# A Strassen-form LoRA kernel: a new order of the units in batch 0, another order of the first loads, and dummy matmuls ahead of the data

### What is the reference?

```python
def reference(x, ids, W, A, B):          # x 8x512x2048, W 8x2048x2048, f32
    w = W[ids]                           # one adapter for each batch row
    x = x + einsum('bsi,boi->bso', x, w)
    Bx = einsum('bni,bri->bnr', x, B[ids])     # rank 16
    return x + einsum('bnr,bor->bno', Bx, A[ids])
```

### What was edited?

Batch 0 takes its units in a list of its own: P1 of tile 0, P1 of 1, P2 of 0, P1 of 2, P2 of 1, P1 of 3, then P5, P6, P4 of tiles 0 to 3, then the old order, with the two P2 left out of the second group. The form of P2 is made ahead of the loop; those of P5, P6, P4 move into the loop's first units. The slots of the weights follow a table, as a P1 weight now stays in its slot until the P5 of its tile is formed. SyncE reads the adapter number first; ScalarE's queue issues the first four x pieces. TensorE runs 14 dummy matmuls of 512 columns on a zeroed tile ahead of the first unit. The other batches keep their order. The core of the diff:

```diff
+WARM = 14
+FIRST_UNITS = ([(0, "P1"), (1, "P1"), (0, "P2"), (2, "P1"), (1, "P2"), (3, "P1")]
+               + [(j, kind) for j in range(4) for kind in ("P5", "P6", "P4")]
+               + [(j, kind) for j in range(4, OT) for kind in KINDS1]
+               + [(j, kind) for j in range(2) for kind in ("P7", "P3")]
+               + [(j, kind) for j in range(2, OT) for kind in KINDS2])
+FIRST_SLOTS = [0, 1, 2, 3, 4, 5, 6, 2, 4, 0, 6, 2, 1, 4, 0, 6, 3, 2, 1, 4, 5, 0]
+FREED_BY_ADD = {9: 6, 12: 9, 16: 12, 20: 15}
+FREED_BY_LOW = {7: 2, 8: 4, 10: 6, 11: 7, 13: 8, 14: 9, 15: 10, 17: 11, 18: 12, 19: 13, 21: 14}
+EYE_STEP = {0: -4, 1: -3, 3: 1, 5: 3, 7: 4, 10: 7}
...
 # SyncE, in the loop
-                    if u == 3 and first:
-                        sp.wait_ge(x_op_done, 12)
+                    if u == 9 and first:
+                        sp.wait_ge(x_op_done, X_FIRST["lo4", 1])
                         for quad in (A11, A21, A12, A22):
                             load_x(b, quad, 0)
...
 # SyncE, at the start
-            sp.dma_start(x_raw[A11][:, :], x_piece(0, A11, 0)).then_inc(first_x[0], 16)
-            sp.dma_start(x_raw[A12][:, :], x_piece(0, A11, 1)).then_inc(first_x[1], 16)
             first_id = adapter(0)
-            load_w(0, first_id)
-            load_w(1, first_id)
...
+            load_w(0, 0, first_id)
+            load_w(0, 1, first_id)
+            load_w(0, 2, first_id)
+            sp.dma_start(x_raw[A21], x_piece(0, A21, 0)).then_inc(first_x[4], 16)
+            sp.dma_start(x_raw[A22], x_piece(0, A22, 0)).then_inc(first_x[5], 16)
+            load_w(0, 3, first_id)
+            sp.dma_start(a21_second, x_piece(0, A21, 1)).then_inc(first_x[6], 16)
+            sp.dma_start(a22_second, x_piece(0, A22, 1)).then_inc(first_x[7], 16)
+            for u in range(4, AHEAD):
+                load_w(0, u, first_id)
...
 # ScalarE, at the start
+            load_first(x_raw[A11], A11, 0, first_x[0])
+            load_first(x_raw[A12], A11, 1, first_x[1])
             act.wait_ge(first_x[0], 16)
             split_form(0, 0, x_raw[A11])
-            split_w(0, 0)
+            load_first(a12_first[0], A12, 0, first_x[2])
+            load_first(a12_first[1], A12, 1, first_x[3])
             act.wait_ge(first_x[1], 16)
             split_form(0, 1, x_raw[A12])
+            split_w(0, 0)
             split_w(0, 1)
...
+            for i in range(2):
+                act.wait_ge(first_x[2 + i], 16)
+                split_form(1, i, a12_first[i])
...
 # VectorE, in the loop
+                    if first and u == 5:
+                        for i in range(2):
+                            dve.wait_ge(x_hi_ready, X_HI_FIRST["hi6", i])
+                            split_form(5, i, (x_raw[A11], x_raw[A12])[i])
...
+                    if first and u == 0:
+                        for i in range(2):
+                            dve.wait_ge(x_hi_ready, X_HI_FIRST["hi2", i])
+                            split_form(1, i, a12_first[i])
+                    if first and u == 1:
+                        add_eye(0, EYE_AT[0, 1])
+                        for i in (4, 5):
+                            dve.wait_ge(first_x[i], 16)
+                        sub(x_raw[A21], x_raw[A21], x_raw[A22]).then_inc(x_op_done, 1)
+                    if first and u == 2:
+                        for i in (6, 7):
+                            dve.wait_ge(first_x[i], 16)
+                        sub(a21_second, a21_second, a22_second).then_inc(x_op_done, 1)
+                        dve.wait_ge(x_hi_ready, X_HI_FIRST["hi5", 0])
+                        split_form(4, 0, x_raw[A21])
+                    if first and u == 3:
+                        dve.wait_ge(x_hi_ready, X_HI_FIRST["hi5", 1])
+                        split_form(4, 1, a21_second)
+                    if first and u == 4:
...
+                        add(x_raw[A11], x_raw[A11], x_raw[A21]).then_inc(x_op_done, 1)
...
+                        add(x_raw[A12], x_raw[A12], a21_second).then_inc(x_op_done, 1)
+                    if first and u == 6:
+                        for i in range(2):
+                            dve.wait_ge(x_hi_ready, X_HI_FIRST["hi4", i])
+                            split_form(3, i, (x_raw[A22], a22_second)[i])
...
 # VectorE, at the start
+            nc.vector.memset(t_parts[:, :].bitcast(f32), 0.0).then_inc(warm_ready, 1)
             dve.wait_ge(x_hi_ready, X_HI_FIRST["hi1", 0])
             split_form(0, 0, x_raw[A11])
             dve.wait_ge(eye_ready, 1)
             add_eye(0, 0)
-            split_w(0, 0)
             dve.wait_ge(x_hi_ready, X_HI_FIRST["hi1", 1])
             split_form(0, 1, x_raw[A12])
-            add_eye(0, 2)
-            form_w(0, 1)
...
+            split_w(0, 0)
+            add_eye(0, 1)
             all_rows(row)
...
 # TensorE, at the start
+            pe.wait_ge(warm_ready, 1)
+            for _ in range(WARM):
+                nc.tensor.matmul(tb[2][:, :], t_parts[:, :P], t_parts[:, :], start=True, stop=True)
```

More of the change, by code:

```diff
@@ new lines, with unit, place @@
+UNITS_OF = [(j, kind) for j in range(OT) for kind in KINDS1] + [(j, kind) for j in range(OT) for kind in KINDS2]
+FIRST_AT = {which: u for u, which in enumerate(FIRST_UNITS)}
+AT = {which: u for u, which in enumerate(UNITS_OF)}
+def unit(b, u):
+    b, u = b + u // UNITS, u % UNITS
+    return (FIRST_UNITS if b == 0 else UNITS_OF)[u]
+def place(b, j, kind):
+    return (FIRST_AT if b == 0 else AT)[j, kind]
+FIRST_SLOTS = [0, 1, 2, 3, 4, 5, 6, 2, 4, 0, 6, 2, 1, 4, 0, 6, 3, 2, 1, 4, 5, 0]
+SLOT_OF = FIRST_SLOTS + [0] * (BATCH * UNITS - len(FIRST_SLOTS))
@@ new lines, with slot, seeds @@
+for n in range(len(FIRST_SLOTS), BATCH * UNITS):
+    SLOT_OF[n] = SLOT_OF[n - WSLOTS]
+LOADS_OF = [SLOT_OF[:n + 1].count(slot) for n, slot in enumerate(SLOT_OF)]
+FREED_BY_ADD = {9: 6, 12: 9, 16: 12, 20: 15}
+FREED_BY_LOW = {7: 2, 8: 4, 10: 6, 11: 7, 13: 8, 14: 9, 15: 10, 17: 11, 18: 12, 19: 13, 21: 14}
+def slot(b, u):
+    return SLOT_OF[b * UNITS + u]
+EVICTS, SEEDS = 40, 16
+def seeds(b, u):
+    order = [n for n in range(UNITS) if unit(b, n)[1] in ("P2", "P3")]
+    return b * SEEDS + order.index(u) + 1
@@ L68, in w_form_numbers, with row_seeded, evicts @@
+def row_seeded(b, j):
+    return seeds(b, place(b, j, "P3"))
+def evicts(b, u):
+    j, kind = unit(b, u)
+    return b * EVICTS + {"P6": 3 * j + 1, "P5": 3 * j + 2, "P4": 3 * j + 3, "P7": 24 + 2 * j + 2}[kind]
+EYE_STEP = {0: -4, 1: -3, 3: 1, 5: 3, 7: 4, 10: 7}
+EYE_AT = {(0, step): u for u, step in EYE_STEP.items()}
+for n in range(BATCH * UNITS):
+    if n not in EYE_STEP and unit(0, n)[1] in EYE_KINDS:
+        EYE_AT[divmod(n - 4, UNITS)] = n % UNITS
 def w_form_numbers():
-    events = [(u - 4, 0, "eye", u) for u in range(2 * UNITS) if unit(u)[1] in EYE_KINDS]
@@ L71, in w_form_numbers, with w_form @@
-    events += [(u - 3, 1, "add", u) for u in range(2 * UNITS) if unit(u)[1] in ADD_KINDS]
-    return {(kind, u): n + 1 for n, (_, _, kind, u) in enumerate(sorted(events))}
+    units = range(BATCH * UNITS)
+    events = [(EYE_STEP.get(n, n - 4), 0, "eye", n) for n in units if unit(0, n)[1] in EYE_KINDS]
+    events += [(n - 3, 1, "add", n) for n in units if unit(0, n)[1] in ADD_KINDS]
+    return {(kind, n): i + 1 for i, (_, _, kind, n) in enumerate(sorted(events))}
 W_FORM = w_form_numbers()
+def w_form(b, u, kind):
+    return W_FORM[kind, b * UNITS + u]
@@ L79 @@
 X_HIS = {"hi2": 1, "hi7": 2, "hi3": 3, "hi1": 7, "hi5": 8, "hi4": 9, "hi6": 10}
[L80 to L83, removed]
+X_FIRST = {("lo1", 0): 1, ("lo1", 1): 2, ("lo2", 0): 3, ("lo2", 1): 4, ("s1", 0): 5, ("s1", 1): 6,
+           ("lo5", 0): 7, ("lo5", 1): 8, ("s2", 0): 9, ("s2", 1): 10, ("lo6", 0): 11, ("lo6", 1): 12,
+           ("lo4", 0): 13, ("lo4", 1): 14}
+for piece in range(2):
+    for n, name in enumerate(("s3", "lo7", "a22_a12", "s4", "lo3")):
+        X_FIRST[name, piece] = 14 + 5 * piece + n + 1
+X_HI_FIRST = {("hi1", 0): 1, ("hi1", 1): 2, ("hi2", 0): 3, ("hi2", 1): 4, ("hi5", 0): 5, ("hi5", 1): 6,
+              ("hi4", 0): 7, ("hi4", 1): 8, ("hi6", 0): 9, ("hi6", 1): 10,
+              ("hi7", 0): 11, ("hi3", 0): 12, ("hi7", 1): 13, ("hi3", 1): 14}
 def x_op(b, name, piece):
+    if b == 0 and X_OPS[name] <= 6:
+        return X_FIRST[name, piece]
     return 24 * b + 12 + X_OPS[name] + 6 * piece
 def x_hi_op(b, name, piece):
+    if b == 0 and X_HIS[name] <= 3:
+        return X_HI_FIRST[name, piece]
     return 14 * b + 8 + X_HIS[name] + (4 if X_HIS[name] > 6 else 3) * piece
@@ L132, in low_rank_chain @@
         ta = ps("ta", 2 * TOKENS)
-        first_x = [sem(f"first_x{i}") for i in range(6)]
+        first_x = [sem(f"first_x{i}") for i in range(8)]
         x_loaded = [sem(f"x_loaded{i}") for i in range(4)]
@@ L170, in w_landed @@
         def w_landed(b, u):
-            return 16 * (8 * b + u // WSLOTS + 1)
+            return 16 * LOADS_OF[b * UNITS + u]
         def kept_y(j, first=0, count=4):
@@ L205, in adapter, with load_w, w_slot_free @@
```

(139 more changed lines are left out.)

134 lines of the change are left out of this document (46 added, 88 removed).

### What does the profiler show before the change?

The page is one execution under the profiler, slowest core; times in us unless marked ns, Lnnn a source line. Parts: engine busy times, 40 slices in busy tenths (PEclk is TensorE's granted clock), DMA queues, the critical chain, the costliest instruction groups (busy, mean ns, idle before and its releaser), DMA issues.

```text
span 1428.3 us, 29138 instructions
## 1 busy us (share of the span) xinstructions
PE 1389.0 (97%) x11136; PEld 1368.2 (96%) x11136; DVE 1308.5 (92%) x1621; ACT 829.2 (58%) x1136; POOL 55.7 (4%) x67
## 2 busy tenths in 40 slices
PE   3999999999999999999999999999999999999995
PEld 3999999999999999999999999999999999999994
DVE  6899899999999899998899989998999998999774
ACT  3446655566555665557655566556665566555562
POOL 0000000000000000000000000000000000000001
PEclk8999999999999999999999999999999999999997
DMA  6777879998799986998879987899878998798833
GB/s 234 251 225 254 276 248 262 283 271 289 240 288 269 285 282 214 301 275 287 268 228 284 267 297 255 235 282 273 287 245 270 276 278 280 246 268 249 243 119 118
DMA packets 111402, 367.86 MB, mean 258 GB/s; under 512 B 11936, under 2 KB 25248, under 8 KB 111264
## 3 DMA queue, kind: packets, MB, share of 16 engines
q1 hardware_dynamic: 103200, 336.64, 69.4%
q0 software_dynamic: 8064, 29.36, 12.5%
HBM read 303.04 MB, written 62.91 MB: 256 GB/s over the span
## 4 chain that ended last, share of the span: by engine, by line
PE 45%; issue 41%; DMA 5%; DVE 2%; POOL 2%; ACT 1%; SPq 0%; POOLq 0%; ACTq 0%; DVEq 0%
PE tb L825 28%; PE tb L832 14%; DMA outT<-y 5%; PE bx L774 2%; POOL outT L532 1%; PE ta L787 1%; DVE w_lo L552 1%; ACT w_hi L336 1%; DVE form_lo L552 0%; DVE x_first L549 0%; POOL kept L544 0%; ACT form_hi L336 0%; ACT y L336 0%; ACT tb L336 0%; SPq L217 0%
## 5 line engine op out<-in xcount | busy, mean ns | idle before, releaser
L825 PE MATMUL tb<-form_hi,w_hi 128*128 128x256 f32 x3584 | 881.7, 284 | 18.5 <-ACT w_hi L336 11.9
L825 PE MATMUL tb<-form_lo,w_hi 128*128 128x256 f32 x3584 | 880.8, 283 | 0.0
L336 ACT ACTIVATE w_hi<-w_raw 128x1024 fp32r<-128x1024 f32 x448 | 474.0, 1058 | 491.7 <-PE tb L825 420.1
L825 PEld LDWEIGHTS tb<-form_hi,w_hi 128*128 128x128 f32 x3584 | 688.5, 192 | 24.8 <-ACT w_hi L336 10.5
L825 PEld LDWEIGHTS tb<-form_lo,w_hi 128*128 128x128 f32 x3584 | 688.8, 192 | 5.5
L552 DVE TENSOR_TENSOR w_lo<-w_raw,w_hi 128x1024 fp32r<-128x1024 f32 x448 | 543.1, 1220 | 43.4 <-ACT w_hi L336 41.9
L832 PE MATMUL tb<-form_hi,w_lo 128*128 128x256 f32 x3584 | 504.4, 283 | 5.6 <-DVE w_lo L552 5.6
L832 PEld LDWEIGHTS tb<-form_hi,w_lo 128*128 128x128 f32 x3584 | 463.0, 192 | 6.0 <-DVE w_lo L552 5.8
L549 DVE TENSOR_TENSOR w_raw<-w_raw 128x1024 f32<-128x1024 f32 x256 | 312.1, 1219 | 0.0
L532 POOL DMA_DIRECT2D outT<-y x56 | 48.8, 871 | 1284.2 <-ACT y L336 1284.2
L552 DVE TENSOR_TENSOR form_lo<-kept,form_hi 128x1024 fp32r<-128x1024 f32 x62 | 75.6, 1219 | 0.2
(11 more groups left out here) (44 smaller groups left out, 516.5 us busy)
## 6 DMA issues: line engine op xcount, KB each, us to landing
w_raw<-wT SPq DMA_DIRECT2D x448, 512.0 KB, 4.9
kept<-xT SPq DMA_DIRECT2D x62, 512.0 KB, 5.8
outT<-y SPq DMA_DIRECT2D x56, 512.0 KB, 6.6
outT<-y POOLq DMA_DIRECT2D x56, 512.0 KB, 7.7
x_first<-xT SPq DMA_DIRECT2D x48, 512.0 KB, 5.7
a_raw<-aT SPq DMA_DIRECT2D x56, 128.0 KB, 5.6
outT<-kept SPq DMA_DIRECT2D x8, 512.0 KB, 4.9
y<-xT SPq DMA_DIRECT2D x2, 512.0 KB, 8.7
```

The lines of the kernel that those rows point to most:

```text
L336: return nc.scalar.activation(out, in_, COPY)
L825: last = nc.tensor.matmul(out, w_hi[u % 2][:, k * P:(k + 1) * P], x[:, k * HALF_TOK:(k + 1) * HALF_TOK], start=k == 0 and n == 0 and kind ...
```

### How long did it take before?

| what | value |
|---|---|
| time, median of 3 runs | 1430.43 us (1427.32 to 1431.64) |
| profiled execution: time, span | 1430.03 us, 1428.3 us |
| PE (TensorE matmul) busy | 1389.0 us, 97% |
| DVE (VectorE) busy | 1308.5 us, 92% |
| ACT (ScalarE) busy | 829.2 us, 58% |
| granted TensorE clock, mean | 0.989 |
| moved by DMA | 367.86 MB, mean 258 GB/s |

### What happened to the run time?

About level: a run takes 0.38% less time than it did.

The kernel after the change takes 1425.56 us (median of 6 runs, 1423.07 to 1426.08) against 1430.31 us before (6 runs): ratio 0.9962, 95% interval 0.9951 to 0.9974. The change gains 4.75 us where 12 were forecast, and 1425.56 us lies above the range. The profiled spans are 1422.0 and 1428.3 us; the traced execution of the changed kernel (1423.68 us) is one of its two fastest, so the traces lie 6.3 us apart.

The account below looks back on a forecast made before the run. TensorE was taken to bound the steady part, with VectorE just as full; the start gains 13 us, 1 us is taken back, and nothing later shortens: 1430.4 - 12 = 1418.4 us, range 1411 to 1424.

Parts of the forecast that it names:

- the two gaps of 5.4 and 5.6 us: Start of batch 0: TensorE idles 5.4 us for the low part of a form and 5.6 us for w_lo before the change.
- the wait for the first product: Kernel start: first product waits until 10.5 us; weights asked for about 1 us earlier should start it near 9.5 us.
- VectorE's 27 large and six small operations: Up to the ninth unit's low weights: 32.9 us of VectorE work, putting the tenth unit at about 42 us.
- TensorE's own 35.6 us: First nine units: TensorE alone, from 9.5 us at 2.9 us a unit, would reach the tenth at 35.6 us.
- the full clock from the first product: First units: products run at the full clock from near 9.5 us if the dummies' effect lasts until then.
- From then on VectorE stays full, about in step with TensorE, and I take 1 us back for that.: After the tenth unit: VectorE full and level with TensorE, so only 1 us of the 13 us gain is lost.
- the sentence on the slow side: First two groups: low clock through eight units, 3.3 us more each, and late x or weights, 3 us: 1447 us; slower 0.03.

### Why was the prediction wrong?

**The main cause.** The change brought TensorE 11 us ahead by the tenth unit and lost 5.4 us of them again between 60 and 80 us, where 124 products (TensorE's matmuls, 24 to a unit) started instead of 169. There VectorE, which works in program order, took 14.3 us for three units that TensorE does in 8.6 us: 8.2 us of the units' own work, 3.4 us on the second group's forms, and 2.7 us of waiting for transfers, because four x loads, 2 MB, were issued in a row at 49 us ahead of weights. Either surplus taken away alone gave back about 3 us in the medians: with the four loads issued one a unit and nothing else changed the kernel took 1421.6 us against 1430.5 before (8.9 us instead of 4.75), and with three of the sums for those forms done on an eighth of their columns (the rest left out) it took 1422.55 us against 1429.7. With the loads cut to 64 KB each, VectorE did not wait at all and 159 products started in that window.

**Right: which gaps go.** The forecast said that the two gaps of 5.4 and 5.6 us and the wait for the first product would give way to an early start held back by VectorE in the sixth to ninth unit. Measured: first product at 8.86 us (forecast 9.5), stalls for low weights of 1.40 and 1.05 us at 32 and 37 us, one of 1.15 us for high weights at 39 us, and the tenth unit at 43.7 us (forecast 42). The gain there is 11.3 us for a forecast of 13. Counting VectorE's 27 large and six small operations, rather than TensorE's own 35.6 us, was the step that made this good: VectorE had the low weights of the ninth unit ready at 41.6 us, as summed. The sum left out that TensorE would run most of that unit's products 0.213 us apart after its waits, so that it came to these weights only at 42.56 us.

**Not met: the full clock from the first product.** It was tied to the dummies' effect lasting. They ended at 6.8 us, TensorE idled 2.0 us, and the products still started 0.213 us apart (256 columns at 1.2 GHz) until 12.0 us. In other traces with the same 14 dummies some of the first products, and in one of six all of the first unit, ran 0.12 us apart, so whether the effect lasts that long differed between executions. It was not worth anything: with 1 dummy instead of 14 the kernel took 1425.23 us, the same, and by the fifth unit the traces with either rate are level within 0.3 us (24.90 us in the changed kernel, 24.95 us where the whole first unit ran at the full clock, 25.22 us with 1 dummy). The Trainium skill, page "TensorE: Matmul & The Clock Gate", Part 1, says that the default state is throttled and activity releases the throttle; the trace agrees so far as the changed kernel's first products, behind the idle time, ran at the lower rate until 12.0 us and at the higher one from there.

**The step that failed: "From then on VectorE stays full, about in step with TensorE, and I take 1 us back for that."** This is the sentence on what follows the tenth unit: the two engines were to keep step, and 1 us of the gain to be lost. The term was 1 us and measured 5.4 us. Two things were left out of it. First, VectorE's average was in step, but its work was not evenly spread: the three operations on the second group's forms, 3.4 us, fall within three units; two of them, and a third sum right after, are what the run with the shortened sums made small. Second, full was read as never waiting. P1's weights now keep their slots until the P5 of their tile is formed, so the weights of units 7 to 21 are asked for four to seven units ahead instead of seven throughout, and behind the x loads the four weight loads issued from 51 to 57 us landed after 8.3 to 10.6 us (median of the weight loads from 30 to 80 us: 4.8 us). The diff showed both the slot table and the x loads moved to unit 9; late x and weights were named only in the sentence on the slow side. That sentence also priced a unit at the low clock too high: it took eight products as 2.07 us, but that span has the end of the last one in it; they start 0.213 us apart, so 24 products cost 2.2 us more and not 3.3. The Trainium skill, page "DMA: Bandwidth & Descriptors", section "Queues, rings and completion order", says that each DMA engine consumes a ring's descriptors in order; the trace agrees, as the weights issued behind the x loads were late at either place: behind the row at 49 us they took up to 10.6 us, behind the row at 40 us the first took 6.7 us where the same load had taken 3.7 us.

**What moving the loads showed.** Issued in a row four units earlier, at 40 us, the x loads left no wait at 57 us, but VectorE then waited 3.9 us for weights at 46 us and the kernel took 1427.1 us, no faster than the changed kernel's 1425.6. Behind that row the first weights were also issued 1.6 us later, as SyncE had the four x loads to issue first. It is the row of four, not its hour, that costs; the kernel before lost 1.3 us of TensorE's time behind such a row as well.

**And the clock once more.** After the second of TensorE's stalls (2.07 us; the first was 1.33 us), products ran 0.213 us apart until 73.6 us, which cost 1.7 of the 5.4 us. With the loads spread there was one stall of 2.0 us, and the granted clock of that window read 1.00 instead of 0.91; that accounts for about half of the 23 products gained there.

What stays open: the changed kernel was not tried with both the loads spread and VectorE's operations moved apart, nor with the loads in a row and the weights asked for seven units ahead. Why some stalls of about 2 us are followed by the low clock and others are not is open too.

### What carries over to other kernels?

When a change takes gaps out of the start, follow the engine that is full next, operation by operation, over the following units: sum its work between two of its products' deadlines, with the operations of other stages that happen to fall there, and compare that with the bounded engine's pace. Where buffers are held longer, work out how many units ahead each load can now be issued, and do not put several large loads in a row in front of loads with a short lead: one a unit instead of four at once gave 2.9 us here in the medians. An average share of 92 to 100% says nothing about either.

### What did the runs show of the hardware that was not expected?

Behind four loads of 512 KB in a row, weight loads of 512 KB took 8.3 to 10.6 us from issue to landing (median 4.8 us over 30 to 80 us). With the row four units earlier the first weights behind it took 6.7 us, where the same load had taken 3.7 us, and were issued 1.6 us later, and VectorE's wait grew from 1.6 to 3.9 us. Fourteen dummy matmuls over 5.1 to 5.7 us, followed by 1.75 to 2.36 us of idle time, left the first products at 1.2 GHz in two of six traces, at 2.4 GHz for only four to six products in three, and at 2.4 GHz for the whole first unit in one. A stall of about 2 us is followed by the low clock in some runs and not in others: after one of 2.07 us in the changed kernel and one of 1.85 us with the sums shortened the products ran 0.21 us apart for some 3 to 4 us, after one of 1.99 us with the loads spread 0.12 us at once.
